# Attention normalisation: inverse softmax sums transposed as 8 rows and spread by a product with a 0/1 constant, with the next h transposes ahead of it

### What does this kernel compute?

```python
h = shift_token(x)                        # second half of the features comes from the token before
q, k, v = split(h @ wqkv, 3)              # 8 heads of 64
q, k = rotary_xpos(l2norm(q) * qs, l2norm(k) * ksc)
sim = einsum('bhwid,bhwjd->bhwij', q * 8, look_around(k))   # window of 128 tokens and the one before
attn = softmax(where(mask, -max, sim))
o = einsum('bhwij,bhwjd->bhwid', attn, look_around(v))
x = x + o @ wo                            # then a gated feed-forward layer
```

### What does the change do?

VectorE no longer repeats the inverse sums. TensorE transposes the 128 x 8 inverse sums into eight rows of bank 7, VectorE copies those eight rows to `rinvT`, and four products with the constant `head_ones` (8 x 512, a row of ones per head over its 64 columns) spread them over the partitions. `head_ones` is written once by GpSimd at the start. The transposes of h for tile i+2 come ahead of the spread and of the second half of the weighted values on TensorE, and the evictions of h ahead of the spread copy on ScalarE and of the normalisation on VectorE.

```diff
--- before.py
+++ after.py
@@ -119,6 +119,7 @@
         hT_hi = [sb(f"hT_hi{b}", [P, KD, P], F32R) for b in range(2)]
         hT_lo = [sb(f"hT_lo{b}", [P, KD, P], F32R) for b in range(2)]
         mhalf8 = sb("mhalf8", [P, H])
+        head_ones = sb("head_ones", [H, INNER])
 
         win_raw = stage[:, 0:KD * PROJ_PAD].rearrange("p (k n) -> p k n", k=KD)
         wout_raw = stage[:, KD * PROJ_PAD:KD * PROJ_PAD + CH * D].rearrange("p (k n) -> p k n", k=CH)
@@ -221,7 +222,7 @@
         nb = sb("nb", [P, H])
         rs = sb("rs", [P, H])
         rinv = sb("rinv", [P, H])
-        rinvs = sb("rinvs", [P, H, DH])
+        rinvT = sb("rinvT", [H, P])
         with ExitStack() as actx:
             def ab(name, shape, dt=F32):
                 return sb(name, shape, dt, actx)
@@ -357,7 +358,8 @@
         a_on = sem("a_on")
         a_rBp = sem("a_rBp")
         a_rB = sem("a_rB")
-        a_rinvs = sem("a_rinvs")
+        a_rTp = sem("a_rTp")
+        a_rT = sem("a_rT")
         a_oT_hi = sem("a_oT_hi")
         a_oT_lo = sem("a_oT_lo")
         a_wo = sem("a_wo")
@@ -1165,6 +1167,8 @@
             head_factors(0)
             gp.wait_ge(squares_ld, 16)
             gp.wait_ge(m_small_ld, 16)
+            gp.tensor_tensor(head_ones[:].rearrange("p (h d) -> p h d", h=H), ident[0:H, 0:H].unsqueeze(2).broadcast_to([H, H, DH]),
+                             ones64[0:H, :].unsqueeze(1).broadcast_to([H, H, DH]), ALU.mult)
             for k in range(TAPS):
                 last = gp.tensor_tensor(tap_squares[:, k], ident.unsqueeze(1).broadcast_to([P, CH - CV, P]),
                                         convw[:, k, CV:CH].unsqueeze(2).broadcast_to([P, CH - CV, P]), ALU.mult)
@@ -1331,13 +1335,18 @@
                 last = pe.transpose(psum[:, 1, a * P:(a + 1) * P], rk[:, a * P:(a + 1) * P], ident)
             last.then_inc(a_kTp, 1)
 
-        def spread_sums(pe, l, i):
-
-            pe.wait_ge(a_rinvs, qn(l, i) + 1)
+        def transpose_sums(pe, l, i):
+
+            pe.wait_ge(a_rinv, qn(l, i) + 1)
             if i + 1 < TILES:
                 pe.wait_ge(a_V, kvn(l, i) + 2)
+            pe.transpose(psum[0:H, 7, 0:P], rinv[:], ident).then_inc(a_rTp, 1)
+
+        def spread_sums(pe, l, i):
+
+            pe.wait_ge(a_rT, qn(l, i) + 1)
             for a in range(PAIRS):
-                last = pe.transpose(psum[:, 7, a * P:(a + 1) * P], rinvs[:, 2 * a:2 * a + 2, :].rearrange("p h d -> p (h d)"), ident)
+                last = pe.matmul(psum[:, 7, a * P:(a + 1) * P], head_ones[:, a * P:(a + 1) * P], rinvT[:], start=True, stop=True)
             last.then_inc(a_rBp, 1)
 
         def output_bank(i):
@@ -1423,15 +1432,17 @@
                     for _ in range(2):
                         pe.matmul(psum[0:DH, 1, 0:2 * P], V[:, 0, 0:DH], V[:, 0, 0:2 * P], start=True, stop=True, skip_group_check=True)
                     group_transpose(pe, l * FG)
+                    transpose_sums(pe, l, i)
+                    weigh_v(i, 0)
                 else:
                     transpose_k(pe, l, i + 1)
-                weigh_v(i, 0)
-                if not last:
+                    weigh_v(i, 0)
+                    transpose_sums(pe, l, i)
                     transpose_q(pe, l, i + 1)
+                if i + 2 < TILES:
+                    transpose_h(pe, l, i + 2, keys_out=i + 1)
                 spread_sums(pe, l, i)
                 weigh_v(i, 1)
-                if i + 2 < TILES:
-                    transpose_h(pe, l, i + 2, keys_out=i + 1)
 
             if l == 0:
                 mamba_ended(pe)
@@ -1509,9 +1520,9 @@
                     ffn_weights_hi(i - Q0 - 1)
                 if not last:
                     queries_hi(act, l, i + 1)
-                spread(i)
                 if i + 2 < TILES:
                     shifted_hi(act, l, i + 2)
+                spread(i)
 
             if l == 0:
                 mamba_ended(act)
@@ -1576,8 +1587,10 @@
                 n = qn(l, i)
                 ve.wait_ge(a_exp, 2 * n + 2)
                 ve.reciprocal(rinv[:], rs[:]).then_inc(a_rinv, 1)
-                ve.wait_ge(a_rinv, n + 1)
-                ve.tensor_copy(rinvs[:], rinv[:].unsqueeze(2).broadcast_to([P, H, DH])).then_inc(a_rinvs, 1)
+
+            def sums_out(i):
+                ve.wait_ge(a_rTp, qn(l, i) + 1)
+                ve.tensor_copy(rinvT[:], psum[0:H, 7, 0:P]).then_inc(a_rT, 1)
 
             def outputs(i):
                 ve.wait_ge(a_oT_hi, qn(l, i) + 1)
@@ -1606,13 +1619,15 @@
                 probs(i, 1)
                 if not last:
                     keys_lo(ve, l, i + 1)
+                    sums_out(i)
                     queries_lo(ve, l, i + 1)
                 else:
+                    sums_out(i)
                     group_scaled(ve, l * FG)
                     group_low(ve, l * FG, 0)
-                normalise(i)
                 if i + 2 < TILES:
                     shifted_lo(ve, l, i + 2)
+                normalise(i)
 
             if l == 0:
                 mamba_ended(ve)
```

### What does the profiler show before the change?

One profiled execution on the slowest core, in us unless ns is written; L12 is line 12 of the kernel. 1 busy time (PEld: TensorE's weight loads), 2 busy tenths in 40 slices (PEclk: granted clock), 3 DMA queues, 4 the chain that ended last, 5 costly groups with the idle time before them and its releaser, 6 DMA issues.

```text
span 397.6 us, 6648 instructions; the slowest of 8 cores (393.7 to 397.6 us)
## 1 busy us (share of the span) xinstructions
PE 345.6 (87%) x2388; PEld 282.2 (71%) x2388; DVE 292.8 (74%) x826; ACT 215.4 (54%) x478; POOL 176.2 (44%) x153
## 2 busy tenths in 40 slices
PE   7797988899957996899999789898899999889982
PEld 4576666588747874678878579787678877579881
DVE  3676868478867474789988867887789998846674
ACT  1578557466621122468679656335568778553330
POOL 2212665165583277166687404016348678202030
PEclk9989899899996698699999999999899999899995
DMA  7800015000000000410000440023000000000001
GB/s 172 321 2 1 2 42 169 2 1 2 1 0 2 0 2 0 158 66 0 2 2 20 136 159 13 2 80 143 0 2 1 2 2 21 2 2 13 2 0 66
DMA packets 4902, 16.02 MB, mean 40 GB/s; under 512 B 646, under 2 KB 2054, under 8 KB 4358
## 3 DMA queue, kind: packets, MB, share of 16 engines
q1 hardware_dynamic: 4870, 15.60, 12.0%
HBM read 14.29 MB, written 0.66 MB: 38 GB/s over the span
## 4 chain that ended last, share of the span: by engine, by line
PE 40%; DVE 28%; POOL 10%; ACT 10%; issue 8%; DMA 2%; POOLq 0%; SPq 0%; DVEq 0%; ACTq 0%
PE psum L395 6%; DVE Pm L1555 5%; PE psum L397 5%; PE psum L396 5%; PE psum L1403 5%; POOL rnk L1643 4%; PE psum L1374 3%; PE psum L579 3%; POOL rk L1646 3%; DVE cacc L874 2%; DMA stage<-w_in 2%; PE psum L1331 2%; DVE gg L1875 2%; ACT ggT_hi L1846 1%; DVE ss L1317 1%
## 5 line engine op out<-in xcount | busy, mean ns | idle before, releaser
L1467 ACT ACTIVATE Pm<-Pm,nb,s8q 128x256 f32<-128x256 f32 x80 | 47.3, 593 | 27.0 <-DVE nb L1560 27.0
L1631 POOL TENSOR_TENSOR t<-t 128x512 f32<-128x512 f32 x11 | 14.2, 1291 | 44.8 <-DVE t L1312 44.8
L395 PE MATMUL psum<-hnT_hi,w_hi 128*128 128x384 f32 (+3 forms) x88 | 28.4, 322 | 4.8 <-DVE hnT_lo L1757 4.8
L395 PE MATMUL psum<-wqkv_hi,hT_hi 128*128 128x512 f32 x64 | 28.9, 452 | 0.9 <-DVE kT_lo L1537 0.7
L1555 DVE CUSTOM_DVE_ANT_0 Pm<-psum,mask_sets 128x256 f32<-128x256 f32 x80 | 29.1, 421 | 0.0
L874 DVE SCALAR_TENSOR_TENSOR cacc<-convx,msm,cacc 128x256 f32<-128x256 f32 x36 | 25.9, 722 | 3.5 <-ACT cacc L695 2.6
L1846 ACT ACTIVATE ggT_hi<-gg 128x384 fp32r<-128x384 f32 (+3 forms) x24 | 11.4, 473 | 30.6 <-DVE gg L1875 30.6
L447 PE MATMUL psum<-idle_data,ones 128*64 128x256 f32 x98 | 25.2, 414 | 2.5 <-DVE ones L1046 2.2
L396 PE MATMUL psum<-hnT_lo,w_hi 128*128 128x384 f32 (+3 forms) x88 | 27.2, 309 | 0.0
L397 PE MATMUL psum<-hnT_hi,w_lo 128*128 128x384 f32 (+3 forms) x88 | 27.1, 307 | 0.0
L396 PE MATMUL psum<-wqkv_lo,hT_hi 128*128 128x512 f32 x64 | 26.6, 416 | 0.0
(11 more groups left out here) (245 smaller groups left out, 1156.0 us busy)
## 6 DMA issues: line engine op xcount, KB each, us to landing
stage<-wqkv SPq DMA_DIRECT2D x2, 1536.0 KB, 8.6
stage<-w SPq DMA_DIRECT2D x2, 1386.0 KB, 8.3
tab<-rot SPq DMA_DIRECT2D x2, 768.0 KB, 11.3
stage<-w SPq DMA_DIRECT2D x2, 768.0 KB, 9.7
stage<-w_in SPq DMA_DIRECT2D x2, 612.0 KB, 8.0
xin<-x_in SPq DMA_DIRECT2D x4, 256.0 KB, 8.8
stage<-wo SPq DMA_DIRECT2D x2, 512.0 KB, 9.4
stage<-w_out SPq DMA_DIRECT2D x1, 512.0 KB, 8.8
```

What stands on the lines that cost most here:

```text
L395: pe.matmul(dst, hi_w, hi_x, start=start, stop=False, skip_group_check=True)
L1467: last = act.activation(Pm[:, at, :, :], Pm[:, at, :, :], ACT.Exp, bias=nb[:, head:head + 1], scale=s8q[:, head:head + 1], accum_out=rs[:, ...
L1631: gp.tensor_tensor(t1[:, 1, :], t1[:, 1, :], t2[:, 1, :], ALU.add).then_inc(a_ksum, 1)
```

### How fast was the old version?

| | |
|---|---|
| time, median of 3 runs | 401.38 us (399.64 to 401.71) |
| profiled execution: its own time | 399.41 us |
| profiled execution: span of the slowest core | 397.6 us |
| mean granted TensorE clock, cores 0 to 7 | 0.937 to 0.955 |
| TensorE matmul busy | 345.6 us (87%) |
| VectorE busy | 292.8 us (74%) |
| ScalarE busy | 215.4 us (54%) |
| GpSimd busy | 176.2 us (44%) |
| chain that ended last, by engine | TensorE 40%, VectorE 28%, GpSimd 10%, ScalarE 10%, issue 8%, DMA 2% |

### What was expected?

The prediction took a loop of GpSimd, TensorE and VectorE to bound each step, with TensorE back to back up to the scores. Eight steps at 0.15 us made about +1.2 us: 402.4 us, range 400.2 to 404.6.

### What happened to the run time?

Change in run time: +1.0%.

| | before | changed |
|---|---|---|
| time, median of 6 runs each | 401.34 us | 406.16 us |
| ratio, changed to before | | 1.0103 (95% interval 1.0063 to 1.0142) |
| profiled execution, span of the slowest core | 397.6 us | 402.8 us |
| span of core 7 in the profiled execution | 397.6 us | 400.6 us |
| VectorE busy, slowest core | 292.8 us | 283.1 us |

The change is slower by about 1%. Two of the six runs of the changed kernel (417.03 and 423.45 us) had one die in a slower state, at a lower granted clock; the median holds them and the ratio leaves them out. TensorE has 50 products more: 40 of the spread, and ten transposes of the sums.

What follows compares the result with a forecast made beforehand.

Steps and rivals of the forecast that it cites:

- The size of the spread products: TensorE, each attention step: four spread products keep the size of the four transposes they replace, together 0.44 us, and are priced alike.
- The bound: Regular attention step, about 14.3 us: a loop through GpSimd, TensorE and VectorE, with TensorE back to back from key transposes to scores.
- The sum of the steps: Ten attention steps in two layers: eight steps pay 0.15 us each, about +1.2 us in all.
- the gap of 0.29 us: TensorE, ahead of the scores in one step: this existing gap should absorb the new transpose, so that step pays nothing.
- The transposed sums: TensorE, ahead of the scores: one new transpose, estimated 0.11 us, with one more semaphore wait 0.11 to 0.2 us per step.
- the earlier h transposes: TensorE's queue: only reordered; removes the 0.23 us wait for hT_lo ahead of the key projection, but that is slack.
- The removed copy of 1.36 us: VectorE: not on the chain, as VectorE idled 0.44 us behind it awaiting ScalarE's query half; removal gives nothing directly.
- The named way to a slow end: Late TensorE-VectorE-TensorE round trip: TensorE waits 0.29 us more in ten steps besides 0.11 us, about 405.4 us; slower by over 0.5%: 0.27.

### Why was the prediction wrong?

- **The size of the spread products was the step that failed.** The prediction priced the four products that spread the inverse sums over the partitions like the four transposes they replace, 0.44 us. From the group's first weight load to that of the next group, the four transposes took 0.63 us (188.59 to 189.22) and the four products 1.09 us (189.76 to 190.85): 0.46 us more in each step, on TensorE's back-to-back stretch that sets the pace. (The chain of waits says 0.44 and 1.08 us.) An fp32 product was two instructions in this trace, an fp32 transpose one. This is the main cause of the measured +1.03% (0.63 to 1.42%): with the constant and the eight rows kept as fp32r, one instruction per product and everything else as changed, the kernel took 0.9997 (0.9975 to 1.0019) of the time before; and the kernel before with nothing changed but its spread transposes issued as plain fp32 products took 1.0101 (1.0060 to 1.0143).
- **The price could have been read before.** The weighted values are plain fp32 products too; eight of them are written per half step, and the chain of before shows them as sixteen records:

```profile
187.25 1.02 PE psum L1403 x16
...
188.86 0.44 PE psum L1340 x4
```

  The spread transposes, four written, are four records. The Trainium skill's page FP8 and Floating Point Precision, section TensorE Precision Notes, says that true fp32 takes four passes through the array. The trace agrees in direction, with two records a product against one a transpose; passes within a record it does not show.
- **The bound was read rightly.** TensorE works without a wait from the key transposes to the scores in a regular step, and what is added there is paid: that stretch went from 4.22 to 4.79 us and the step from 14.34 to 14.90 us, 0.57 and 0.56 us.
- **The sum of the steps.** The prediction had 0.15 us in eight steps, 1.2 us (which on 401.38 us makes 402.6, not the 402.4 us given). In the first layer on core 7, the three steps that transpose h pay 0.56 us each, the step ahead of the last 0.46 us (4.02 us became 4.48 us), the last step 0.61 us, together 2.75 us; the layer's spread ended 2.69 us later (234.71 us against 232.02 us, from the same start at 172.25 us). In the step ahead of the last, the gap of 0.29 us that the prediction had absorb the new transpose did fill, but 0.75 us had come, a wait of 0.22 us for the eight rows among it.
- **The transposed sums and the earlier h transposes.** The prediction had 0.11 to 0.2 us for the extra transpose and nothing for the order. Both were right in size: the transposed sums and the queries take 0.51 us where the queries alone took 0.39 us, and the h transposes take 0.48 us ahead of the spread where they took 0.49 us behind it. What it did not see is that the order hides a wait: with the old order put back in the changed kernel, TensorE waited 0.21 us for the eight rows and the step was 0.16 us longer.
- **The removed copy of 1.36 us.** Predicted to give nothing, since VectorE waited for ScalarE behind it. In the old order that is borne out by the trace, and the idle time there grew from 0.44 to 0.85 us. But the copy's removal is what lets the new order work: with the copy kept and the order alone changed, TensorE waited 0.44 us in each step that transposes h for the keys to be read out, and the kernel took 1.0098 (1.0064 to 1.0131) of the time before.
- **The named way to a slow end** was a late round trip of the sums from TensorE over VectorE and back, 405.4 us. The time came near it (406.16 us) by luck, for another reason: in the changed kernel TensorE waited for the eight rows only in the step ahead of the last of each layer, 0.4 us in all.
- **The granted clock blurs one profile.** On core 7 the spans differ by 3.0 us only, less than the two layers' steps would make. In the second layer's last step of the kernel before, the granted clock was 0.72 of full speed, a mean of the 2.4 and the 1.2 GHz level: full from 339 to 341 us, where TensorE was busy 0.55 us, and half from 341.0 to 343.5 us. In the corresponding stretch of the changed kernel it was 1.00. The stretches, first before, then changed (from:to, length, busy us of PE, PEld, DVE, ACT and POOL, PEclk, DMA share, GB/s):

```profile
339.00:343.50 4.50, 3.05 (x14) 2.66 (x15) 4.35 (x27) 3.77 (x13) 0.61 (x1) 0.72 0.02 5
```

```profile
343.00:347.50 4.50, 2.62 (x20) 1.95 (x18) 4.43 (x26) 3.19 (x12) 0.82 (x1) 1.00 0.01 2
```

  The layer's difference there was 1.18 us instead of 2.69 us. In the profile of before five of the eight cores have a stretch at half the clock there, in that of the changed kernel none, so the steps are compared at full clock and the times by their ratio.

### What carries over to other kernels?

Count the records of an operation against the calls that wrote them before pricing its replacement: the same shape in the same number format was two instructions as a product and one as a transpose, and on an engine that works back to back the difference is the result. Replacing a long operation of an engine with slack by a short one on the engine that sets the pace pays only if the new one is as cheap as the one that goes. A copy that lies in slack in one order may lie on the path in another, so an order and the copy that it depends on are to be judged together. What a short group takes is better read from weight load to weight load than from the chain of waits, whose cuts go by modelled ends: for the spread the chain said 0.64 us a step, and the kernel before with its spread alone made products lost 0.45 us a step.

### What did the runs show of the hardware?

A 128-column fp32 product of eight rows was no cheaper than one of 128 rows: 270 ns a record at the median in the changed kernel, 275 ns with all 128 rows, and eight of them took 1.09 and 1.10 us from their first weight load to that of the next group. (The chain gives 1.08 and 0.89 us for these two groups. It counts from the modelled end of the transpose ahead, which lies 0.07 us behind the first weight load in one, 189.83 and 189.76 us, and 0.27 us behind it in the other, 190.53 and 190.26 us.) The copy that repeats the inverse sums took from 0.43 us, in the last step of a layer with GpSimd idle, to 1.54 us elsewhere, median 1.36 us; in the step shown, GpSimd was adding the rotated queries at the same time. That this overlap is what lengthens the copy was not tried.
